# Routing weights applied to the gated activations, ten experts summed in four PSUM banks

**Trace summary.** How to read it: one execution, slowest core, us unless ns; L and a number is a source line. 1 busy time by engine, 2 the same in 40 slices (tenths; PEclk the granted TensorE clock), 3 DMA queues, 4 the chain that set the end, 5 groups by cost and what they waited for, 6 DMA issues and landing times. The chain is left out here.

```text
span 1587.4 us, 26288 instructions
## 1 busy us (share of the span) xinstructions
PE 1470.8 (93%) x8162; PEld 1173.6 (74%) x8162; DVE 1320.1 (83%) x2170; ACT 1026.6 (65%) x1764; POOL 552.1 (35%) x508
## 2 busy tenths in 40 slices
PE   5699999969999669999999999999999999689897
PEld 4366566537878548888888888888888888568686
DVE  7878777548888749999999999999999999778696
ACT  5256556635555358878778887778887787455353
POOL 4211212121454234453355433454433540023342
PEclk9899999989999779999999999999999999899899
DMA  3500010021540395334443444443444531205600
GB/s 129 180 21 21 21 31 11 1 100 22 121 72 1 113 280 119 82 80 105 106 106 88 86 102 94 106 102 85 90 106 92 116 82 40 85 18 96 106 11 27
DMA packets 88770, 129.22 MB, mean 81 GB/s; under 512 B 9089, under 2 KB 63489, under 8 KB 88705
## 3 DMA queue, kind: packets, MB, share of 16 engines
q1 hardware_dynamic: 88224, 126.82, 33.9%
q0 software_dynamic: 480, 1.57, 0.5%
HBM read 46.40 MB, written 15.86 MB: 39 GB/s over the span
## 5 line engine op out<-in xcount | busy, mean ns | idle before, releaser
L318 ACT ACTIVATE ab_PTh<-PS 128x512 fp32r<-128x512 f32 x512 | 278.9, 598 | 149.5 <-PE PS L272 147.9
L324 DVE TENSOR_TENSOR ab_PTl<-PS,ab_PTh 128x512 fp32r<-128x512 f32 x512 | 329.1, 684 | 43.0 <-ACT ab_PTh L318 38.5
L298 DVE TENSOR_REDUCE ab_nmax<-PS 128x1 f32<-128x1024 f32 x256 | 310.7, 1214 | 8.8 <-PE PS L260 8.8
L304 ACT ACTIVATE ab_probs<-PS,ab_nmax 128x1024 f32<-128x1024 f32 x256 | 288.3, 1126 | 0.0
L272 PE MATMUL PS<-ident,ab_probs 128*128 128x128 f32 x2048 | 266.3, 273 | 0.4 <-DVE ab_PTl L324 0.3
L272 PEld LDWEIGHTS PS<-ident,ab_probs 128*128 128x128 f32 x2048 | 237.7, 141 | 27.6 <-issue 1.4
L258 PE MATMUL PS<-ab_K,ab_QS 128*128 128x512 f32 x512 | 223.6, 437 | 8.8 <-PEq L1327 6.5
L777 DVE TENSOR_REDUCE pa_NMP<-PS 128x4 f32<-128x512 f32 x288 | 179.2, 684 | 56.9 <-PE PS L657 56.1
L260 PE MATMUL PS<-ab_K,ab_QS 128*128 128x512 f32 x512 | 202.1, 395 | 0.0
L289 PE MATMUL PS<-ab_PTl,ab_V 128*128 128x512 f32 x512 | 201.4, 393 | 0.0
L748 ACT ACTIVATE ca_PT<-PS 128x1024 f32<-128x1024 f32 (+1 forms) x192 | 149.1, 810 | 80.7 <-PE PS L688 78.6
(11 more groups left out here) (213 smaller groups left out, 2603.8 us busy)
## 6 DMA issues: line engine op xcount, KB each, us to landing
e_cw<-cw SPq DMA_DIRECT2D x16, 1024.0 KB, 26.3
ab_K<-ab_rh SPq DMA_DIRECT2D x62, 256.0 KB, 4.3
ab_K<-ab_T SPq DMA_DIRECT2D x62, 256.0 KB, 5.1
ab_T<-ab_raw SPq DMA_DIRECT2D x120, 128.0 KB, 2.3
ab_VS<-v_b SPq DMA_DIRECT2D x16, 512.0 KB, 5.6
ab_QS<-ab_rh SPq DMA_DIRECT2D x31, 256.0 KB, 2.9
ab_QS<-ab_T SPq DMA_DIRECT2D x31, 256.0 KB, 3.7
e_W<-in_f_w SPq DMA_DIRECT2D x20, 384.0 KB, 6.3
```

Source lines behind the costliest of these rows:

```text
L298: nc.vector.tensor_reduce(nmax[:, k % 4:k % 4 + 1], src, AX.X, ALU.max, negate=True).then_inc(A.max_ready, 1)
L304: nc.scalar.activation(prob[k % 2][:, 0:w], flat(bank(k))[:, 0:w], ACT.Exp, bias=nmax[:, k % 4:k % 4 + 1], scale=1.0, **kw).then_inc(A.p_r ...
L318: nc.scalar.activation(part(k, PTh, a, b), src(m, a, b), ACT.Copy).then_inc(A.ph_ready, 1)
L324: nc.vector.tensor_tensor(part(k, PTl, a, b), src(m, a, b), part(k, PTh, a, b), ALU.subtract).then_inc(A.pl_ready, 1)
```

**Old kernel.**

- median of 3 (lowest, highest): 1585.75 us (1584.57, 1586.02)
- the profiled execution, its span: 1589.16 us, 1587.4 us
- PE busy: 1470.8 us (93%)
- DVE busy: 1320.1 us (83%)
- ACT busy: 1026.6 us (65%)
- POOL busy: 552.1 us (35%)
- DVE `low` (L1086): 142.3 us, mean 889 ns, x160
- DVE `gate` (L1016): 109.1 us, mean 682 ns, x160
- POOL addition to Y (L909): 84.1 us, mean 1313 ns, x64

**Computes.**

```python
def _ffn(x, w1, w2, w3):
    return silu(x @ w1.T) * (x @ w3.T) @ w2.T        # 128 -> 256 -> 128
shared = sum of two _ffn (sw1, sw2, sw3)
logits = xf @ router_w.T + expert_bias
rw, sel = top_k(logits, 2);  rw = softmax(rw)
combine = einsum('tk,tke->te', rw, one_hot(sel, 8))
out = sum over 8 experts of combine[:, e] * _ffn(xf, w1[e], w2[e], w3[e])  + shared
```

**Modification.**

`take` on VectorE and the addition on GpSimd are gone. GpSimd multiplies G by the routing weight in SBUF before `high` and `low` read it, for all halves from w = 16 on. Each block of 512 tokens has a PSUM bank of its own, in which all ten experts accumulate; ScalarE copies the four banks to Y at the end. `up` runs five halves ahead of `down`'s first half in place of three, `high` and `low` follow `gate` three halves behind in place of one, Gh and Gl have eight buffers (were four), G has four as before. The normaliser's work tile shares the memory of Y.

```diff
-    AHEAD, GBUF, WBUF = 3, 4, 3
+    AHEAD, GBUF, WBUF = 5, 8, 3
+    BEHIND, GN = 3, 4
...
-        G = [sb(f"G{i}", [P, C], f32) for i in range(GBUF)]
+        G = [sb(f"G{i}", [P, C], f32) for i in range(GN)]
-        tmp = [sb(f"tmp{i}", [P, C], f32) for i in range(4)]
...
         # gpsimd
-            for n in range(4 * SH, NQ):
-                y = Y[:, n % 4 * C:(n % 4 + 1) * C]
-                pool.wait_ge(y_taken, n + 1)
-                if n >= 4 * SH + 4:
-                    pool.wait_ge(y_out, n - 4 * SH - 3)
-                nc.gpsimd.tensor_tensor(y, y, tmp[n % 4][:, :], ALU.add).then_inc(y_out, 1)
-                if n % 4 == 0 and n // 4 + 2 < NX:
-                    split(pool, n // 4 + 2)
+            for w in range(8 * SH, NW):
+                x, t = w // 8, (w // 2) % 4
+                if w % 8 == 0:
+                    e = x - SH
+                    pool.wait_ge(cw_ld[cw_part(e)], 16 * sum(cw_part(i) == cw_part(e) for i in range(NE)))
+                pool.wait_ge(g_ready, w + 1)
+                nc.gpsimd.tensor_tensor(G[w % GN][:, :], G[w % GN][:, :], cw[:, x - SH, t * C:(t + 1) * C],
+                                        ALU.mult).then_inc(weighted, 1)
+                if w % 8 == 6 and x + 2 < NX:
+                    split(pool, x + 2)
         # tensor, down(n)
-                if n >= 2:
-                    pe.wait_ge(y_taken, n - 1)
...
-                    ins = nc.tensor.matmul(PS[:, 4 + n % 2, :], high, Gh[s][:, :], start=False, stop=hh == 1)
+                    ins = nc.tensor.matmul(PS[:, 4 + t, :], high, Gh[s][:, :], start=False,
+                                           stop=x == NX - 1 and hh == 1)
         # scalar
             def high(w):
-                act.wait_ge(g_ready, w + 1)
+                if w < 8 * SH:
+                    act.wait_ge(g_ready, w + 1)
+                else:
+                    act.wait_ge(weighted, w - 8 * SH + 1)
...
-                if w > 0:
-                    high(w - 1)
+                if w >= BEHIND:
+                    high(w - BEHIND)
...
+            for t in range(4):
+                act.wait_ge(y_done, NQ - 3 + t)
+                nc.scalar.activation(Y[:, t * C:(t + 1) * C], PS[:, 4 + t, :], ACT.Copy).then_inc(y_out, 1)
         # vector, gate(w)
-                if w >= GBUF:
-                    dve.wait_ge(gl_ready, w - GBUF + 1)
+                if w >= GN:
+                    dve.wait_ge(gl_ready, w - GN + 1)
...
-            def take(n):
...
                 if w + 1 < NW:
                     gate(w + 1)
-                low(w)
-                if w >= 3 and w % 2 == 1:
-                    take((w - 3) // 2)
+                if w + 1 >= BEHIND:
+                    low(w + 1 - BEHIND)
```

More of the change, by code:

```diff
@@ L144, in _, with normaliser @@
                 ins.then_inc(tr_ready, 1)
-def normaliser(nc, tag, c, X, xh, xl, ident, PS, b0):
+def normaliser(nc, tag, c, X, xh, xl, ident, PS, b0, nrm):
     class L: pass
@@ L153, in normaliser @@
     sem = lambda n: c.enter_context(nc.semaphore(f"{tag}_{n}"))
-    nrm = sb("nrm", [P, NT, E], f32)
     bn = sb("bn", [P, NT, 6], f32)
@@ L830, in experts @@
         sl = [sb(f"sl{i}", [P, C], f32) for i in range(4)]
-        G = [sb(f"G{i}", [P, C], f32) for i in range(GBUF)]
+        G = [sb(f"G{i}", [P, C], f32) for i in range(GN)]
         Gh = [sb(f"Gh{i}", [P, C], f32r) for i in range(GBUF)]
         Gl = [sb(f"Gl{i}", [P, C], f32r) for i in range(GBUF)]
-        tmp = [sb(f"tmp{i}", [P, C], f32) for i in range(4)]
         Y = sb("Y", [P, N], f32)
-        h_ready, silu_ready, g_ready, gh_ready, gl_ready, y_done, y_taken, y_out, tr, w_hi, w_ready = (
-            sem(n) for n in ("h_ready", "silu_ready", "g_ready", "gh_ready", "gl_ready", "y_done", "y_taken", "y_out",
+        h_ready, silu_ready, g_ready, weighted, gh_ready, gl_ready, y_done, y_out, tr, w_hi, w_ready = (
+            sem(n) for n in ("h_ready", "silu_ready", "g_ready", "weighted", "gh_ready", "gl_ready", "y_done", "y_out",
                              "tr", "w_hi", "w_ready"))
@@ L870, in split @@
             nc.gpsimd.tensor_tensor(wl[j][:, :], W[:, i, :], wh[j][:, :], ALU.subtract).then_inc(w_ready, 1)
-        L = normaliser(nc, f"{tag}_ln", c, X, xh, xl, ident, PS, 4)
+        L = normaliser(nc, f"{tag}_ln", c, X, xh, xl, ident, PS, 4, Y[:, :].rearrange("p (t e) -> p t e", e=E))
         block = c.enter_context(nc.Block())
@@ L946, in down @@
                     high, low = wh[x % WBUF][:, col:col + P], wl[x % WBUF][:, col:col + P]
-                    nc.tensor.matmul(PS[:, 4 + n % 2, :], high, Gl[s][:, :], start=hh == 0, stop=False)
-                    nc.tensor.matmul(PS[:, 4 + n % 2, :], low, Gh[s][:, :], start=False, stop=False)
-                    ins = nc.tensor.matmul(PS[:, 4 + n % 2, :], high, Gh[s][:, :], start=False, stop=hh == 1)
+                    nc.tensor.matmul(PS[:, 4 + t, :], high, Gl[s][:, :], start=x == 0 and hh == 0, stop=False)
+                    nc.tensor.matmul(PS[:, 4 + t, :], low, Gh[s][:, :], start=False, stop=False)
+                    ins = nc.tensor.matmul(PS[:, 4 + t, :], high, Gh[s][:, :], start=False,
+                                           stop=x == NX - 1 and hh == 1)
                 ins.then_inc(y_done, 1)
@@ L976, in _ @@
             for t in range(4):
-                pe.wait_ge(y_out, NQ - 4 * SH - 3 + t)
+                pe.wait_ge(y_out, t + 1)
                 for a in range(4):
@@ L985, in high @@
             def high(w):
-                act.wait_ge(g_ready, w + 1)
+                if w < 8 * SH:
+                    act.wait_ge(g_ready, w + 1)
+                else:
+                    act.wait_ge(weighted, w - 8 * SH + 1)
                 if w >= GBUF:
                     act.wait_ge(y_done, (w - GBUF) // 2 + 1)
-                nc.scalar.activation(Gh[w % GBUF][:, :], G[w % GBUF][:, :], ACT.Copy).then_inc(gh_ready, 1)
+                nc.scalar.activation(Gh[w % GBUF][:, :], G[w % GN][:, :], ACT.Copy).then_inc(gh_ready, 1)
             L.root_of(act)
@@ L1005, in _ @@
                     nc.scalar.activation(e, dif, ACT.Exp).then_inc(exp_ready, 1)
-            high(NW - 1)
+            for w in range(NW - BEHIND, NW):
+                high(w)
+            for t in range(4):
+                act.wait_ge(y_done, NQ - 3 + t)
+                nc.scalar.activation(Y[:, t * C:(t + 1) * C], PS[:, 4 + t, :], ACT.Copy).then_inc(y_out, 1)
         @block.vector
@@ L1013, in gate @@
                 dve.wait_ge(silu_ready, w + 1)
-                if w >= GBUF:
-                    dve.wait_ge(gl_ready, w - GBUF + 1)
-                nc.vector.tensor_tensor(G[w % GBUF][:, :], sl[w % 4][:, :], PS[:, 2 + w % 2, :],
+                if w >= GN:
+                    dve.wait_ge(gl_ready, w - GN + 1)
+                nc.vector.tensor_tensor(G[w % GN][:, :], sl[w % 4][:, :], PS[:, 2 + w % 2, :],
                                         ALU.mult).then_inc(g_ready, 1)
@@ L1064, in route @@
                 ins.then_inc(routed, 1)
-            def take(n):
[L1067 to L1082, removed]
             def low(w):
                 dve.wait_ge(gh_ready, w + 1)
-                tt(Gl[w % GBUF][:, :], G[w % GBUF][:, :], Gh[w % GBUF][:, :], ALU.subtract).then_inc(gl_ready, 1)
+                tt(Gl[w % GBUF][:, :], G[w % GN][:, :], Gh[w % GBUF][:, :], ALU.subtract).then_inc(gl_ready, 1)
             L.statistics(dve)
@@ L1111, in _ @@
                     nc.vector.tensor_copy(cT[:, :], PS[:, TURN % 2, 0:P]).then_inc(cT_ready, 1)
-            take(NQ - 1)
+            for w in range(NW + 1 - BEHIND, NW):
+                low(w)
             for t in range(4):
```

**Effect.** New time over old: 1.0077, so slower.

| | before | changed |
|---|---|---|
| median (lowest, highest), 4 runs each on one chip | 1585.88 us (1584.57, 1587.38) | 1598.55 us (1597.16, 1600.43) |
| the profiled execution, its span | 1589.16 us, 1587.4 us | 1597.16 us, 1595.4 us |
| PE busy | 1470.8 us (93%) | 1475.6 us (92%) |
| DVE busy | 1320.1 us (83%) | 1283.2 us (80%) |
| POOL busy | 552.1 us (35%) | 671.5 us (42%) |

The ratio is 1.0077, 95% interval 1.0062 to 1.0091: 12.7 us slower. VectorE has 37 us less to do and GpSimd 119 us more, and neither number is the answer. The profiled execution of the kernel before took 3.3 us more than its median, so the traces show only 8.0 of the 12.7 us between the two.

The account below looks back on a forecast made before the run. The prediction took TensorE to bound the expert layers, stopping where routing weights are late. Net +3 us a layer for the weights and +3 for GpSimd gave 2 x 6 = +12 us: 1598 us, range 1586 to 1611 us.

Parts of the forecast that it names:

- TensorE bounds the layer, so lightening VectorE gives nothing in the steady stretch: Expert layers: TensorE is busy without a gap, six matmuls take about 1.34 us; taking `take` off VectorE gives nothing.
- The weights' arrival costs 6 us a layer, less about 2.5 at the start; the tail gives back 0.5: At x = 4: three groups more left, 4.0 us, restart 3.4 us for 1.4; 6.0 us a layer, net +3.
- GpSimd and VectorE exclude each other, +3 us a layer: x = 4 to 7: sharing SBUF operands, GpSimd needs 17.4 us an expert against TensorE's 16.1; +3 us a layer.
- The tail is 0.5 us a layer shorter: End of each expert layer: the tail loses an addition, 0.5 us net.

**Why the total was right, and which steps were not.**

**The main cause.** The changed kernel is 12.7 us slower because it needs the routing weights before their transfer has brought them, with more work and a longer restart behind the landing. With the wait for the weights taken out of both kernels (a resident tile is multiplied in their place), the kernel before took 1573.97 us and the changed one 1575.63. They are 1.7 us apart where they were 12.7, so 11 us hang on the wait. GpSimd's product lies on the way from a landing to TensorE's restart, and in the tail: with products of 8 columns in place of 512, all waits in place, the difference shrank from 12.7 to 4.3 us. The 11 and the 8.4 us overlap and can't be added.

**TensorE bounds the layer, so lightening VectorE gives nothing in the steady stretch.** Right. In 100 us without the wait there are 442 matmuls before and 443 after, with VectorE busy 88.8 and 77.0 us.

**The weights' arrival costs 6 us a layer, less about 2.5 at the start; the tail gives back 0.5.** The traces show the layer in four stretches. The landing is the start of the first product with x = 4's weights; a layer ends where the next one's statistics begin.

| changed less before, us | forecast | first layer | second layer |
|---|---|---|---|
| first silu to the landing | -2.5 | -2.4 | -3.8 |
| landing to restart | +2.0 | +2.6 | +2.5 |
| restart to last silu, two groups of six matmuls more | +2.7 | +2.5 | +1.6 |
| last silu to the end, the third group more | +0.8 | +3.3 | +1.7 |

The mechanism was right: `down` can't go ahead of the weighted half, so when x = 4's weights land TensorE has three groups more left, and the restart leads through product, `high`, `low` and `gate`. From landing to restart it measured 3.94 us in the first layer (436.23 to 440.17), for 1.34 before (437.85 to 439.19); 3.4 and 1.4 were forecast. Of the first row only 1.4 and 1.6 us are the change's: so much sooner after the first silu do the weights set out (32.9 us for 34.3, and 32.9 for 34.6). The other 1.1 and 2.2 us are transfers that took less time in this execution (50.6 us for 51.7, and 55.2 for 57.4). These 3.3 us would explain most of what the two traces lie closer (8.0 us) than the medians (12.7), but only one execution of each was traced. So the gain at the start was put about 1 us a layer too high.

**What the forecast left out: x = 2.** Only x = 4 was spoken of. The changed kernel stops at x = 2 as well, 4.31 and 5.09 us, where the kernel before had at most 0.28. The later stall at x = 4 hides most of it, since x = 4 has to wait for its own landing anyway. It shows in full as soon as x = 4's wait is shortened: with five semaphores in place of four, so that x = 4 waits for one megabyte instead of three, the kernel before fell to 1572.90 us and the changed one to 1589.92, 17.0 us apart.

**GpSimd and VectorE exclude each other, +3 us a layer.** The exclusion is there, but the cost was wrong: this step failed. A product takes 1.74 us in the usual case where it takes 1.29 alone. The Trainium skill, page "SBUF — State Buffer", section "Who interferes with whom", states it: an instruction of VectorE with two SBUF inputs contends with one of GpSimd that reads SBUF. The trace agrees, and `gate`, with one input in PSUM, kept its time (682 ns before, 687 after). But the sum that made GpSimd too slow, 17.4 us an expert against TensorE's 16.1, was mis-sized. In the kernel without the wait the eight products took 1.68 us each, sharing included (1.29 and 0.45 were forecast), and the cast 0.82 us (1.3 was forecast). GpSimd came round in 16.3 us, and so did TensorE, which had no gap from 410 to 510 us. The term is 0, though it was near: GpSimd was busy 16.11 of those 16.31 us.

**The tail is 0.5 us a layer shorter.** Failed too: from the last silu to the layer's end it took 11.5 us in the first layer and 9.9 in the second, for 8.2 in both before. The third group of matmuls is 1.35 us of that. The saved addition is more than given back by the last product and its `low`, for which TensorE waits 2.29 us where it waited 1.44, and in the first layer the last matmuls ran at a lower clock, below. With products of 8 columns the tail was 8.8 us.

So the 12 us forecast and the 12.7 measured agree because errors cancel: 6 us for a GpSimd limit that isn't there, against about 2 too few for the weights and, by the table, about 3 too few for the tail; some 1.5 us lie between single traces and medians. That the total came out so near is luck. The range held for a reason that was only half the true one.

**What to carry to other kernels.**

Moving an operation upstream of a matmul also moves the moment at which its other operand must be there; look first for when that operand lands, and count the work that is left at that moment in the program order of each kernel. An engine that is busy 97% isn't a limit as long as the one it feeds has no gap, and its operation still costs time wherever a wait has just ended, here 1.5 us a restart. And a semaphore that counts several transfers holds the first reader for the last of them: splitting one such group took 13.9 us off the kernel before, more than the change under study moved.

**What the runs showed of the hardware.**

TensorE's granted clock falls behind some idle times and not behind others of the same length. Windows of the changed kernel: behind the idle 5.09 us of the second layer, in the tail of the first behind 2.29 us, and in the tail of the second behind 2.29 us:

```profile
1455.00:1459.00 4.00, 4.00 (x11) 3.14 (x10) 2.81 (x4) 1.11 (x2) 4.00 (x4) 0.50 0.52 116
530.00:534.00 4.00, 3.73 (x11) 2.92 (x12) 1.42 (x3) 1.90 (x4) 0.00 (x0) 0.64 0.00 0
1585.00:1590.00 5.00, 3.52 (x24) 2.93 (x22) 2.48 (x4) 1.20 (x2) 0.00 (x0) 1.00 0.00 0
```

0.50 is the lower of the two levels, 1.2 GHz, with 11 matmuls in 4 us where full speed has about 18. The same 2.29 us of idle time in the second layer's tail, before 1583.75 us, left the clock at 1.00 in the same run (last line); without the wait for the weights both tails had it lower behind 2.30 us (0.71 from 521 to 525 us, 0.57 from 1560 to 1564). The twelve matmuls of the tail took 4.45 us in the first layer (530.27 to 534.72) and 2.86 in the second (1583.75 to 1586.61): the lower clock cost 1.6 us, and the length of the idle time doesn't tell when.

`low` against a product of GpSimd: in the changed kernel without the wait a `low` began at 442.58 us, 0.45 us before a product ended at 443.03, and itself ended at 443.58, after 0.99 us where one alone takes 0.68. So 0.55 of its 0.68 us came after the product, and some 0.13 beside it. The product that started at 442.99 took 1.74 us, 0.45 more than alone.
